# Row maxima of the loop batches through memory: a write and a broadcast read in place of TensorE's products and transposes

## What was changed

In the loop batches (b < 4) "mT" and "bc" are gone. SyncE writes the maxima (m8, four partitions of 512 bytes for each half) to an internal array of 4 KB for each batch ahead of weight tile 28, and ahead of tile 31 it reads that array into all 128 partitions (512 KB into Wf). VectorE makes the logits in task "logits" from Wf in SBUF, in slot 14 where "bc" stood in slot 13; what follows it is moved as well: exponentials from 13 to 14, "sums" and "total" from 15 to 16, "den" from 16 to 17, GpSimd's "sums2" from 14 to 16. W's logits are now written over the maxima, so they wait for P's. The tail (b = 4) keeps its matmuls. The renumbered jobs take the PSUM banks in another rotation.

```diff
@@ -85,7 +85,7 @@
 FILLS_BEFORE = {("stats",): 2, ("bc", 0): 4}
 
 
-BANK = {"xn", "attn", "score", "stats", "mT", "bc", "sums", "total", "rd", "pool"}
+BANK = {"xn", "attn", "score", "stats", "bc", "sums", "total", "rd", "pool"}
 
 
 U_STEPS = HC + 2
@@ -101,14 +101,14 @@
 SLOT_X = {0: [("xc", T3)], 1: [("xc", B21)], 2: [("xs", T4)], 3: [("xc", T4)]}
 SLOT_U = {0: [("score",), ("xn", 0)], 1: [("xn", 1)], 2: [("xn", 2)], 3: [("xn", 3)]}
 SLOT = {2: [("x1", 0)], 3: [("x1", 1)], 5: [("attn",)], 6: [("xn", 0), ("xn", 1)], 7: [("score",), ("xn", 2)], 8: [("xn", 3)],
-        9: [("stats",)], 11: [("mT",)],
-        13: [("bc", 0), ("bc", 1), ("expE",), ("expB",), ("expM",), ("scan",), ("expPW", 0)], 15: [("sums",), ("total",)],
-        16: [("den",)], 18: [("rd", 0, BC), ("rd", BC, CH), ("expPW", 1)], **{19 + c: [("pool", c)] for c in range(CH)}}
+        9: [("stats",)],
+        14: [("logits", 0), ("logits", 1), ("expE",), ("expB",), ("expM",), ("scan",), ("expPW", 0)], 16: [("sums",), ("total",)],
+        17: [("den",)], 18: [("rd", 0, BC), ("rd", BC, CH), ("expPW", 1)], **{19 + c: [("pool", c)] for c in range(CH)}}
 SLOT_EX = {2 * k + 4: k for k in range(PAIRS)}
 SLOT_T1 = {7 * k + 9: k for k in range(QUADS - 1)}
 SLOT_H = {25: 0, 26: 1, 27: 2}
 POOL_SLOT = {0: [("masks",)], 3: [("ex", 0)], 5: [("ex", 1)], 7: [("ex", 2)], 9: [("ex", 3)], 11: [("sums1",), ("ex", 4)],
-             13: [("ex", 5)], 14: [("sums2",)], 15: [("ex", 6)], 17: [("ex", 7)]}
+             13: [("ex", 5)], 15: [("ex", 6)], 16: [("sums2",)], 17: [("ex", 7)]}
 POOL_ROWS = {20 + c: c for c in range(CH)}
 
 
@@ -293,6 +293,7 @@
         w2k = nc.dram_tensor("w2k", (HC, P, 2, W), f32, kind="Internal").ap()
         w2r = nc.dram_tensor("w2r", (HC, P, 2, W), f32, kind="Internal").ap()
         exs = nc.dram_tensor("exs", (NB, NEX, PAIRS, P, 2, PART), f32, kind="Internal").ap()
+        mrow = nc.dram_tensor("mrow", (NB, 2, GROUPS, P), f32, kind="Internal").ap()
 
         xch, xcl = sb("xch", [P, BLOCKS, KH, TT], f32r), sb("xcl", [P, BLOCKS, KH, TT], f32r)
         w1c = sb("w1c", [P, BLOCKS, 2, W], f32r)
@@ -552,6 +554,16 @@
                 sp.wait_ge(fc2_done, fc2s(0, n, OC - 1))
                 sp.wait_ge(w2_out[n % W2R], 32 * (n // W2R + 1))
                 load_w2(n + 4)
+
+            def put_maxima(b):
+                sp.wait_ge(chain, b * NCHAIN + (MAX - NCHAIN))
+                for m in range(2):
+                    sp.dma_start(mrow[b, m], m8[m:P:32, :]).then_inc(m_out, 16)
+
+            def spread_maxima(b):
+
+                sp.wait_ge(m_out, 32 * b)
+                sp.dma_start(Wf[:, :], mrow[b:b + 1].rearrange("o m j n -> o (m j n)").to_broadcast([P, SEQ])).then_inc(m_in, 16)
 
             def load_tile(b, i):
 
@@ -651,6 +663,10 @@
                         load_ex(b, k)
                     if i == 17 + 4 * k:
                         put_ex(b, k)
+                if i == 28:
+                    put_maxima(b)
+                if i == 31:
+                    spread_maxima(b)
                 for c in range(CH):
                     if i == 50 + 2 * c:
                         put_row(b, c)
@@ -1083,22 +1099,13 @@
                     nc.tensor.matmul(bank[:, 0:CH], s8[:, :], sel[:, :], start=True, stop=True)
                     last = nc.tensor.matmul(bank[:, 2 * CH:2 * CH + 1], rep[:, :, :].rearrange("c g k -> c (g k)"),
                                             F8[:, P:P + 1], start=True, stop=True)
-                elif task[0] == "mT":
-                    pe.wait_ge(chain, b * NCHAIN + (MAX - NCHAIN))
-                    last = nc.tensor.matmul(bank[:, 0:CH], m8[:, :], sel[:, :], start=True, stop=True)
-                elif task[0] == "bc" and b == NB:
+                elif task[0] == "bc":
 
                     pe.wait_ge(chain, b * NCHAIN + (MAX - NCHAIN))
                     for i in range(CT):
                         c = task[1] * CT + i
                         last = nc.tensor.matmul(bank[:, i * P:(i + 1) * P], sel[:, c:c + 1].to_broadcast([P, P]), m8[:, :],
                                                 start=i == 0, stop=i == CT - 1)
-                elif task[0] == "bc":
-
-                    wait_used(pe, b, place, ("mT",))
-                    for i in range(CT):
-                        c = task[1] * CT + i
-                        last = nc.tensor.transpose(bank[:, i * P:(i + 1) * P], mT[:, c:c + 1].to_broadcast([P, P]), ident[:, :])
                 elif task[0] == "sums":
                     pe.wait_ge(Elo, b)
                     for c in range(CH):
@@ -1453,7 +1460,10 @@
 
             def exp_W(b, place, half):
                 cols = slice(half * TT, (half + 1) * TT)
-                wait_used(act, b, place, ("bc", half))
+                if b == NB:
+                    wait_used(act, b, place, ("bc", half))
+                else:
+                    act.wait_ge(W_in, 2 * b + (half - 1))
                 nc.scalar.activation(Wf[:, cols], Wf[:, cols], ACT.Exp).then_inc(exp_done, 1)
 
             def split_PW(b, half, i):
@@ -1658,17 +1668,19 @@
                     nc.vector.tensor_copy(st[:, :], bank[:, 0:2 * CH + 1]).then_inc(used, 1)
                     wait_used(dve, b, place, task)
                     row_maxima(b)
-                elif task[0] == "mT":
-                    nc.vector.tensor_copy(mT[:, :], bank[:, 0:CH]).then_inc(used, 1)
-                elif task[0] == "bc":
+                elif task[0] in ("bc", "logits"):
+                    half = slice(task[1] * TT, (task[1] + 1) * TT)
                     if b != NB:
-                        logits_P(bank, task[1])
-                    half = slice(task[1] * TT, (task[1] + 1) * TT)
+                        dve.wait_ge(m_in, 16 * b)
+                        logits_P(task[1])
+
+                        dve.wait_ge(P_in, 2 * b + (task[1] - 1))
+                    maxima_ = bank[:, :] if b == NB else Wf[:, half]
                     cross = TM[:, P + task[1] * CT:P + (task[1] + 1) * CT]
                     nc.vector.scalar_tensor_tensor(
-                        Wf[:, half].rearrange("p (c n) -> p c n", c=CT), bank[:, :].rearrange("p (c n) -> p c n", c=CT),
+                        Wf[:, half].rearrange("p (c n) -> p c n", c=CT), maxima_.rearrange("p (c n) -> p c n", c=CT),
                         st[:, 2 * CH:2 * CH + 1], cross.unsqueeze(2).to_broadcast([P, CT, P]), ALU.add, ALU.add
-                    ).then_inc(used, 1)
+                    ).then_inc(used if b == NB else W_in, 1)
                 elif task[0] == "expE":
                     dve.wait_ge(Ehi, b)
                     lo(groups[:, :, 32 * (GROUPS - 1)], Ef[:, :], groups[:, :, 0]).then_inc(Elo, 1)
@@ -1737,10 +1749,10 @@
                 dve.wait_ge(xres_in[t * OC + oc], 16 * (b + 1))
                 nc.vector.scalar_tensor_tensor(tile, bank[:, :], bcol[:, col:col + 1], tile, ALU.add, ALU.add).then_inc(ysum, 1)
 
-            def logits_P(bank, half):
+            def logits_P(half):
                 for i in range(CT):
                     c = half * CT + i
-                    last = nc.vector.scalar_tensor_tensor(Pf[:, c * P:(c + 1) * P], bank[:, i * P:(i + 1) * P], st[:, c:c + 1],
+                    last = nc.vector.scalar_tensor_tensor(Pf[:, c * P:(c + 1) * P], Wf[:, c * P:(c + 1) * P], st[:, c:c + 1],
                                                           TM[:, TRI], ALU.add, ALU.add)
                 last.then_inc(P_in, 1)
 
```

More of the change, by code:

```diff
@@ L331, in build @@
         mc = sb("mc", [P, 1])
-        m8, mT = sb("m8", [P, P]), sb("mT", [P, CH])
+        m8 = sb("m8", [P, P])
         Ef = sb("Ef", [P, CH])
@@ L416, in build @@
         exp_done = sem("exp_done")
+        m_out, m_in, W_in = sem("m_out"), sem("m_in"), sem("W_in")
         Ehi, Elo = sem("Ehi"), sem("Elo")
@@ L1614, in task_part @@
                 bank, used = (bank_of(b, place, task), read_of(b, place, task)) if task[0] in BANK else (None, None)
-                if task[0] in ("score", "stats", "mT", "bc", "total", "rd", "pool"):
+                if task[0] in ("score", "stats", "bc", "total", "rd", "pool"):
                     dve.wait_ge(job_done, job_no(b, place, task))
```

## The program it belongs to

```
x = x + concat(h @ fc2_w.T + fc2_b, h @ experts_w[e].T + experts_b[e])   # h = gelu(x @ fc1_w.T + fc1_b), exact gelu
scores = tanh(x @ W1 + b1) @ v                        # (4, 1024)
mask   = l <= j, l >= j or l != j, by the batch's type (0, 1 or other)
p      = softmax(where(mask, scores[:, None, :], -1e30))   # (4, 1024, 1024), row maximum per j
x = x + (p @ x) / count(mask)
```

## Baseline

| | before |
|---|---|
| median time | 745.09 us |
| the profiled execution, its time and its span | 744.4 us, 742.7 us |
| PE busy | 728.3 us (98%) |
| DVE busy, ACT busy | 505.9 us (68%), 411.9 us (55%) |
| PE's share of the chain that ended last | 91% |
| granted TensorE clock | 1.000 |
| HBM traffic over the span | 247 GB/s |
| PE waits of the whole span that are over 1 us in total | 5 kinds, 1.1 to 1.7 us each; none in the loop's slots 10 to 20 |

### One profiled run, no edit

How to read it: one execution, slowest core, us unless ns; L and a number is a source line. 1 busy time by engine, 2 the same in 40 slices (tenths; PEclk the granted TensorE clock), 3 DMA queues, 4 the chain that set the end, 5 groups by cost and what they waited for, 6 DMA issues and landing times.

```text
span 742.7 us, 10102 instructions
## 1 busy us (share of the span) xinstructions
PE 728.3 (98%) x3330; PEld 595.0 (80%) x3330; DVE 505.9 (68%) x691; ACT 411.9 (55%) x620; POOL 231.1 (31%) x328
## 2 busy tenths in 40 slices
PE   8999999899999999999999999999999999999986
PEld 6788888687888888888888888888888888888865
DVE  6966586466365559996567557998466555997566
ACT  6865666352558744453566755445365874444365
POOL 3783452300253337000125435300025434700001
PEclk9999999999999999999999999999999999999999
DMA  6899998976698789876579778977559878967403
GB/s 227 293 376 305 378 331 297 370 244 209 192 297 267 252 245 345 262 225 195 172 210 309 254 248 260 360 220 194 166 171 294 270 250 247 297 199 221 139 1 113
DMA packets 141954, 183.93 MB, mean 248 GB/s; under 512 B 11200, under 2 KB 96720, under 8 KB 141904
## 3 DMA queue, kind: packets, MB, share of 16 engines
q1 hardware_dynamic: 137392, 181.18, 75.7%
q10 hardware_dynamic: 4352, 2.10, 1.0%
q0 software_dynamic: 160, 0.01, 0.0%
HBM read 130.82 MB, written 52.43 MB: 247 GB/s over the span
## 4 chain that ended last, share of the span: by engine, by line
PE 91%; issue 2%; DMA 2%; ACT 2%; DVE 2%; SPq 1%; POOL 0%; POOLq 0%; DVEq 0%
PE j L906 10%; PE j L905 10%; PE j L904 10%; PE hA L904 7%; PE hA L906 7%; PE hA L905 7%; PE hF L904 6%; PE hF L906 6%; PE hF L905 6%; PE y L904 4%; PE y L906 4%; PE y L905 4%; PE y L1067 2%; DMA w2c<-w2r 1%; DMA x1T<-in_x 1%
## 5 line engine op out<-in xcount | busy, mean ns | idle before, releaser
L1191 ACT ACTIVATE xch<-h 128x1024 fp32r<-128x1024 f32 x84 | 88.7, 1060 | 103.2 <-PE j L906 99.7
L906 PE MATMUL j<-xch,w1c 128*128 128x512 f32 x340 | 132.5, 390 | 0.0
L904 PE MATMUL j<-xch,w1c 128*128 128x512 f32 x340 | 132.4, 389 | 0.0
L905 PE MATMUL j<-xcl,w1c 128*128 128x512 f32 x340 | 132.4, 389 | 0.0
L1609 DVE TENSOR_TENSOR xcl<-h,xch 128x1024 fp32r<-128x1024 f32 x84 | 105.2, 1256 | 24.8 <-ACT xch L1191 24.7
L760 POOL TENSOR_TENSOR exS<-exS 128x128 f32<-128x128 f32 x32 | 20.6, 644 | 298.7 <-DMA exS<-in_experts_w 265.3
L904 PE MATMUL hA<-xch,w1c 128*128 128x512 f32 x224 | 89.2, 398 | 2.4 <-DVE xcl L1609 1.7
L906 PE MATMUL hA<-xch,w1c 128*128 128x512 f32 x224 | 87.5, 391 | 0.0
L905 PE MATMUL hA<-xcl,w1c 128*128 128x512 f32 x224 | 87.3, 390 | 0.0
L904 PE MATMUL hF<-xch,w1c 128*128 128x512 f32 x218 | 86.7, 398 | 0.2 <-issue 0.2
L906 PE MATMUL hF<-xch,w1c 128*128 128x512 f32 x218 | 85.2, 391 | 0.0
(11 more groups left out here) (329 smaller groups left out, 1379.8 us busy)
## 6 DMA issues: line engine op xcount, KB each, us to landing
w1c<-w1s SPq DMA_DIRECT2D x168, 256.0 KB, 4.1
w1c<-exs SPq DMA_DIRECT2D x120, 256.0 KB, 3.3
exs<-exo SPq DMA_DIRECT2D x32, 640.0 KB, 4.1
w1c<-w2k SPq DMA_DIRECT2D x48, 256.0 KB, 3.1
x1T<-in_x SPq DMA_DIRECT2D x36, 256.0 KB, 5.0
w1s<-w1c SPq DMA_DIRECT2D x8, 768.0 KB, 5.0
out_x<-stageh SPq DMA_DIRECT2D x24, 256.0 KB, 4.1
stageh<-in_fc_w SPq DMA_DIRECT2D x8, 512.0 KB, 6.3
```

Source lines behind the costliest of these rows:

```text
L904: nc.tensor.matmul(ps, ah, bh, start=first, stop=False, skip_group_check=onto)
L905: nc.tensor.matmul(ps, ah, bl, start=False, stop=False, skip_group_check=onto)
L906: return nc.tensor.matmul(ps, al, bh, start=False, stop=last, skip_group_check=onto)
L1191: return nc.scalar.activation(out_, in_, ACT.Copy)
```

## Expected

The prediction took TensorE, busy for 98% of the span, to bound the kernel where the change acts. From 745.1 us it took 3.3 us saved there and added 0.6 us for two tight places: 742.4 us, range 740.9 to 745.2 us.

## On the chip

New time over old: 1.0078, so slower.

The change makes the kernel slower: 751.05 us (median of 7 runs, 749.12 to 755.61) against 745.16 us (7 runs, 744.10 to 747.31); the ratio is 1.0078, 95% interval 1.0054 to 1.0101. The profiled execution is the slowest of the seven, 755.6 us with a span of 753.9 us. A second profile, taken later, is of an execution of 749.3 us (span 747.6 us). I use both. Five of the seven executions had a mean granted TensorE clock of 0.999 or more and took 749.12 to 751.43 us, so most of the loss stands without any fall of the clock.

What follows compares the result with a forecast made beforehand.

Steps and rivals of the forecast that it cites:

- "mT" costs 0.23 us and the transposes 0.88 us: On TensorE, removing "mT" and eight transposes was to save these times: 1.1 us a batch, 3.3 us for three.
- What goes to the DMA queues is free as long as it lands early enough: For each batch, 4 KB out and 512 KB in were to cost nothing, the broadcast landing at 230 to 231 us.
- Weight tile 31 and those behind it leave 0.5 us later and are wanted 1.1 us earlier, 0.2 us a turn with "den": In SyncE's queue, tiles behind the broadcast get tight; with "den" this was put at 0.2 us a batch, 0.6 in all.
- ScalarE's block ends near 236 us, ahead of slot 17, where its copies are wanted: ScalarE's 5.6 us of exponentials, begun about 230.4 us, were to end before slot 17 wants ScalarE's copies.
- "den" gets tight: "den", which ended at 239.8 us, was to stand behind slot 17's additions near 244.4 us, just when TensorE wants it.
- The way to the other side: Broadcast lands 2 us or more late, VectorE waits, TensorE loses 2 us each turn: 747.8 us; chance of slower 0.13.

## Afterwards

### Why the prediction was wrong

The forecast was 742.4 us, a gain of 2.7 us; the kernel lost 5.9 us and came out above the range's 745.2 us.

The main cause: TensorE now waits for weight tiles that reach it late, of which the profile before has none; 7.5 us of such waits in one profile of the change and 4.9 us in the other. They eat the 3.3 us saved and more. Two things make the tiles late, and both act through SyncE's queue: the 512 KB of the broadcast, and the store of expert block 5's sums, which leaves later and stands in the queue ahead of weight tile 37. With the broadcast cut to 32 bytes a partition the kernel took 748.55 us; with that store also put off behind tile 39, 745.87 us, not told from before. With the store alone put off the change took 751.97 us, no less than as it stood. So the broadcast's bytes come first: with the store put off in both kernels, they are the difference between 751.97 and 745.87 us. The short read also ends VectorE's wait sooner, but TensorE waited for VectorE nowhere in the loop of either of these two kernels.

- **"mT" costs 0.23 us and the transposes 0.88 us: right.** Where "mT" stood the starts now follow one another by 0.227 us, and the first turn grew by 1.92 us, against the 2.99 us of its waits less 1.11 us.

- **What goes to the DMA queues is free as long as it lands early enough: this step failed.** I sized the broadcast by its own landing, at 230 to 231 us; it came 6.0 us after its issue, at 232.9 us, or 231.6 us by the slots of before. The harm was to others in the same stretch: the eight weight tiles took 6.5 us to land, where they had taken 4.5 us. The DMA engines were busy for 89% of that stretch before the change and for 99% with it. With 32 bytes for 4 KB a partition the tiles landed in 4.0 us; with the broadcast added to the kernel before, its products, transposes and slots kept, in 6.2 us.

- **Weight tile 31 and those behind it leave 0.5 us later and are wanted 1.1 us earlier, 0.2 us a turn with "den": the mis-sized term.** The waits for tiles 29, 31 and 33 cost 0.84, 0.44 and 1.04 us in the first turn of the slower profile. Besides the slower landing I missed that "sums" moved from ahead of slot 16 to behind it. That takes 3.7 us of matmuls from ahead of tile 33, which is thus wanted 4.8 us earlier and not 1.1. Tile 33 is the wait that stays when the broadcast's bytes are cut and the store is put off, 0.24 to 0.68 us in each turn.

- **ScalarE's block ends near 236 us, ahead of slot 17, where its copies are wanted: this step failed, because it asked for the wrong thing.** The block did end about there by the slots (238.5 less 1.3 us, so 237.2 us), and the copies were in time. But behind the block stands the split of expert block 5; SyncE's store waits for it, and in SyncE's in-order queue the next weight tiles wait for the store. With only the tasks moved by a slot, no broadcast, and TensorE's products kept, the kernel took 749.02 us, and TensorE waited 1.62 us for tile 37 in the first turn. With the store then put behind tile 39 it took 746.38 us. I had followed the moves through ScalarE and VectorE and back to TensorE, and not through SyncE's queue.

- **"den" gets tight: wrong, it costs nothing.** No product of the loop waited for it in either profile of the change.

- **The way to the other side** was to be a broadcast that lands 2 us late or more, with VectorE in its in-order wait and the additions behind it, 2 us in each turn, 747.8 us. It landed 0.6 to 1.6 us later than I had put it. The wait came, 4.06 us long, and VectorE's additions held TensorE nowhere in the loop. It could hold TensorE by way of SyncE, as VectorE splits block 5 too, and the store left 3.05 us late in the change against 2.33 us with the moves alone. In the change this makes no time: with the store put off, the change took 751.97 us.

The causes don't add up. The moves alone cost 3.5 us, the broadcast alone 1.2 us (746.67 us, with an interval that holds no change), and the saving was to be 3.3 us; the sum would be a loss of 1.4 us, and the change lost 5.9 us. What joins them is slack: tiles that are issued no earlier, that land 2 us later and that are wanted 1.1 us (tile 33: 4.8 us) earlier, where the late landing alone had nearly fitted. That the shortfall is just this slack is read from the traces; no run changed the slack by itself. And what is saved on TensorE is handed back at the next tile that is not there, as in the kernel with the short read and the late store, where three waits for tile 33 took 2.1 of the 3.3 us. The Trainium skill, in "DMA: Bandwidth & Descriptors", section "Anatomy of one DMA — SWDGE (gpsimd) path", says that a DMA engine waits for no semaphore and that any such wait is done by the issuing sequencer ahead of the dispatch. The trace agrees: in the change no tile left SyncE between 233.2 us and the store at 241.05 us, and the longest wait of that queue there, 7.9 us, is for VectorE's split of the block.

A smaller part is TensorE's clock. It is not the main one, as the five executions of the change with a mean clock of 0.999 or more took 749.12 to 751.43 us. In the slower profile of the change the tail runs at half clock for a while (us, busy of the engines, clock, DMA share, GB/s, before and after the fall):

```profile
720.00:725.00 5.00, 3.10 (x16) 2.35 (x15) 2.73 (x5) 3.08 (x7) 0.00 (x0) 0.96 0.00 0
725.00:730.00 5.00, 5.00 (x29) 3.97 (x28) 2.15 (x4) 2.39 (x5) 0.00 (x0) 0.70 0.00 0
```

The jobs that the change drops turn the rotation of the PSUM banks, and the tail's first attn product now takes bank 2, which the loop's last job has filled and VectorE has yet to read:

```profile
PE y L1044 <- DVE xnl L1619: 1.9, 1, 1.9
```

Before, its one wait there was 1.58 us long. From the last transpose group of the loop to the tail's statistics it took 9.48 us before, and 9.55 us with the new rotation where the clock held, so the rotation itself costs nothing. But in four of seven profiles of kernels with the new rotation the clock fell behind that wait and the stretch took 11.12 to 11.15 us, 1.6 us more; in none of the four with the old rotation did it. That is seen beside the rotation, and seven traces are few; no run changed the rotation alone.

What stays open: how the 5.9 us of the median split in the executions that were not profiled, as the second profile lost only 3.65 us in the turns and the rest, and the first 9.88 us, with a fall of the clock behind the 2.0 us wait of its second turn (0.50 from 418 to 420 us) and in its tail. The head, up to slot 9 of the first turn, is the same in all these kernels and yet ended between 215.1 and 219.7 us in eleven profiles, so differences of 1 us between medians of four runs are not to be read.

### What to carry to other kernels

Where one engine issues the loads in order, a transfer or a wait put into its queue is paid by whoever needs what stands behind it: follow the queue to the next transfers that the bounding engine wants, and read their slack from issue, landing and use, not only the landing of the new one. A stretch in which the DMA engines are busy for 89% has little room for 512 KB, and work taken or moved away from ahead of a load's use takes its slack with it. A task moved by one slot is a change of its own: time it alone, and when two suspected causes share one queue, remove them together as well as singly, as removing one may show nothing.

### What the runs showed of the hardware

- 512 KB more in a stretch of 14 us in which the DMA engines were busy for 89% raised the landing of 256 KB tiles from a median of 4.5 us to 6.5 us, and to 6.2 us where the broadcast was added to the kernel before; a broadcast read of 4 KB for all 128 partitions took 5.9 to 6.7 us to land in the change's two profiles, and one of 32 bytes still 3.7 to 4.7 us.
- TensorE's granted clock fell to 0.50, 1.2 GHz of 2.4 GHz, in the tail behind a single wait of 1.9 us in some executions and not in others of the same kernel: in the slower profile of the change it did, in the second it did not. This row is of the slower one, between two stretches at 0.75 and 0.89:

```profile
725.55:727.55 2.00, 2.00 (x8) 1.68 (x7) 0.95 (x2) 0.68 (x2) 0.00 (x0) 0.50 0.00 0
```

  The Trainium skill, in "TensorE: Matmul & The Clock Gate", section "Part 1: The HAM clock gate (the "warmup" mystery)", names 1.2 GHz and 2.4 GHz as the two states of this gate; the trace agrees here, with 1.00 and 0.50, and 0.75 and 0.89 in stretches that hold a change.
- With the short read and the late store, the four executions whose mean clock was 0.998 or more took 743.50 to 745.39 us, and the six below took 745.72 to 748.90 us; the kernel before had a median of 745.43 us beside them.
